# The product of gate and up kept in its PSUM bank instead of SBUF

### Which function is being tuned?

```python
def _L0_ffn_ref(x, gate_w, gate_z, gate_s, up_w, up_z, up_s, down_w, down_z, down_s):
    ...
    gate_proj = dequantize(gate_w, gate_s, gate_z, GROUP_SIZE, dt)
    up_proj = dequantize(up_w, up_s, up_z, GROUP_SIZE, dt)
    down_proj = dequantize(down_w, down_s, down_z, GROUP_SIZE, dt)
    gate = jax.nn.silu(jnp.dot(x, gate_proj))
    up = jnp.dot(x, up_proj)
    return jnp.dot(gate * up, down_proj)
```

### What does the change do?

The product is written over the gate's part of the PSUM bank instead of over silu(gate) in `fsg`. Its high part (ScalarE) and its low part (VectorE) are taken from the bank. The bank is therefore free for pass d + 2 when both parts of pass d are done, and `fsg` when the product is done; the semaphores follow.

```diff
+    def gate_part(d):
+
+        return bP[d % 2][:, :].rearrange("p (f u t) -> p f u t", f=2, u=2)[:, :, 0, :]
@@ gate_up(d), TensorE
                 if d >= 2:
-                    pe.wait_ge(S["act_sg"], d - 1)
-                    pe.wait_ge(S["dve_hv"], d - 1)
+                    pe.wait_ge(S["act_hh"], d - 1)
+                    pe.wait_ge(S["dve_hl"], d - 1)
@@ silu_hidden(d), ScalarE
                 if d >= 2:
-                    act.wait_ge(S["dve_hl"], d - 1)
+                    act.wait_ge(S["dve_hv"], d - 1)
@@ hidden_hi(d), ScalarE
-                act.activation(hf[:, 0, d % 2, :], fsg[:, d % 2, :], ACT.Copy).then_inc(S["act_hh"], 1)
+                act.activation(hf[:, 0, d % 2, :].rearrange("p (f t) -> p f t", f=2), gate_part(d), ACT.Copy).then_inc(S["act_hh"], 1)
@@ hidden(d) and hidden_lo(d), VectorE
             def hidden(d):
                 dve.wait_ge(S["act_sg"], d + 1)
-                v = fsg[:, d % 2, :].rearrange("p (f t) -> p f t", f=2)
-                dve.tensor_tensor(v, bP[d % 2][:, :].rearrange("p (f u t) -> p f u t", f=2, u=2)[:, :, 1, :], v, ALU.mult
+                up = bP[d % 2][:, :].rearrange("p (f u t) -> p f u t", f=2, u=2)[:, :, 1, :]
+                dve.tensor_tensor(gate_part(d), up, fsg[:, d % 2, :].rearrange("p (f t) -> p f t", f=2), ALU.mult
                                   ).then_inc(S["dve_hv"], 1)
...
-                dve.tensor_tensor(hf[:, 1, d % 2, :], fsg[:, d % 2, :], hf[:, 0, d % 2, :], ALU.subtract).then_inc(S["dve_hl"], 1)
+                hi, lo = (hf[:, part, d % 2, :].rearrange("p (f t) -> p f t", f=2) for part in range(2))
+                dve.tensor_tensor(lo, gate_part(d), hi, ALU.subtract).then_inc(S["dve_hl"], 1)
```

### Where does the old version spend its time?

The page is one execution under the profiler, slowest core; times in us unless marked ns, Lnnn a source line. Parts: engine busy times, 40 slices in busy tenths (PEclk is TensorE's granted clock), DMA queues, the critical chain, the costliest instruction groups (busy, mean ns, idle before and its releaser), DMA issues.

```text
span 486.9 us, 8595 instructions; the slowest of 8 cores (477.8 to 486.9 us)
## 1 busy us (share of the span) xinstructions
PE 438.5 (90%) x2867; PEld 241.7 (50%) x2914; DVE 396.0 (81%) x639; ACT 379.7 (78%) x610; POOL 373.6 (77%) x245
## 2 busy tenths in 40 slices
PE   0877897999899979999899999999999998969985
PEld 0633444455445544555445545554565554528662
DVE  3385686897999789989997968797888779985794
ACT  4664895897999599789968999799899889726331
POOL 5691682899599949996889699969989999964150
PEclk9988998999999989999989999999999999997999
DMA  7832373249352925283526453725535454244210
GB/s 212 239 102 103 101 227 92 88 133 272 95 176 93 295 89 174 89 293 96 175 88 226 139 174 128 227 92 175 194 114 172 135 174 122 85 161 160 85 45 22
DMA packets 24379, 71.33 MB, mean 146 GB/s; under 512 B 6147, under 2 KB 6957, under 8 KB 24336
## 3 DMA queue, kind: packets, MB, share of 16 engines
q1 hardware_dynamic: 24336, 70.78, 45.7%
HBM read 70.09 MB, written 0.67 MB: 145 GB/s over the span
## 4 chain that ended last, share of the span: by engine, by line
PE 49%; DVE 16%; ACT 10%; POOL 7%; issue 7%; DMA 7%; SPq 3%; POOLq 0%; ACTq 0%; DVEq 0%
PE bank L442 14%; PE bank L443 14%; PE bank L441 14%; DMA wst<-w_in 6%; DVE hid L1339 5%; POOL wr L1829 5%; PE bank L546 3%; ACT yhl L1028 2%; DVE yhl L1467 1%; ACT hid L936 1%; ACT wr L911 1%; DVE fst L1489 1%; PE bank L678 1%; POOL mh L1836 1%; DVE x2f L1386 1%
## 5 line engine op out<-in xcount | busy, mean ns | idle before, releaser
L1829 POOL TENSOR_TENSOR wr<-wst,wr 128x1024 bf16<-128x1024 f32 x104 | 223.9, 2170 | 23.4 <-ACT wr L911 23.4
L1339 DVE SCALAR_TENSOR_TENSOR hid<-bank,cparam,hid 128x511 f32<-128x511 f32 (+2 forms) x192 | 142.9, 746 | 32.2 <-ACT hid L936 27.6
L441 PE MATMUL bank<-hT,wr 128*128 128x512 bf16 (+1 forms) x310 | 113.2, 369 | 8.2 <-DVE hid L1339 5.5
L911 ACT ACTIVATE wr<-wst 128x1024 bf16<-128x1024 f32 x104 | 108.1, 1053 | 11.2 <-DMA wst<-w_in 8.4
L443 PE MATMUL bank<-hT,wr 128*128 128x512 bf16 (+1 forms) x318 | 115.7, 368 | 0.3
L442 PE MATMUL bank<-hT,wr 128*128 128x512 bf16 (+1 forms) x314 | 114.6, 369 | 0.5
L1845 POOL TENSOR_TENSOR x<-x2f,x 128x512 bf16<-128x512 f32 x48 | 55.6, 1159 | 39.9 <-ACT x L1009 39.8
L936 ACT ACTIVATE hid<-bank,cparam 128x512 f32<-128x512 f32 x64 | 49.6, 776 | 22.7 <-PE bank L443 22.4
L441 PEld LDWEIGHTS bank<-hT,wr 128*128 128x128 bf16 x320 | 31.8, 99 | 41.9 <-DVE hid L1339 8.1
L443 PEld LDWEIGHTS bank<-hT,wr 128*128 128x128 bf16 x320 | 31.7, 99 | 35.1 <-issue 1.9
L442 PEld LDWEIGHTS bank<-hT,wr 128*128 128x128 bf16 x320 | 31.7, 99 | 31.5 <-issue 1.6
(11 more groups left out here) (275 smaller groups left out, 939.0 us busy)
## 6 DMA issues: line engine op xcount, KB each, us to landing
wst<-w_in SPq DMA_DIRECT2D x72, 512.0 KB, 4.2
wst<-w_out SPq DMA_DIRECT2D x32, 512.0 KB, 3.7
fst<-wgu SPq DMA_DIRECT2D x8, 512.0 KB, 5.8
wst<-wgu SPq DMA_DIRECT2D x6, 512.0 KB, 4.0
fw<-sgu SPq DMA_DIRECT2D x4, 512.0 KB, 8.0
wst<-wdn SPq DMA_DIRECT2D x4, 512.0 KB, 3.9
fst<-wdn SPq DMA_DIRECT2D x3, 512.0 KB, 4.5
hid<-x SPq DMA_DIRECT2D x4, 256.0 KB, 3.7
```

What stands on the lines that cost most here:

```text
L441: pe.matmul(out_ap, a_hi, b_hi, start=first, stop=False)
L911: act.activation(wr[:, 0, n % RS, :], wst[:, r % RW, :], ACT.Copy).then_inc(S["act_Wh"], 1)
L1339: dve.scalar_tensor_tensor(out=o, in0=src, scalar=cparam[:, g, i, 3 - d:4 - d], in1=o, op0=ALU.mult, op1=ALU.add).then_inc(S["dve_tap"] if ...
L1829: pool.tensor_tensor(wr[:, 1, n % RS, :], wst[:, RAW_AT["unit", n] % RW, :], wr[:, 0, n % RS, :], ALU.subtract).then_inc(S["pool_Wl"], 1)
```

### What were the times without the change?

| what | value |
|---|---|
| median of 3 runs | 491.35 us (486.96 to 493.68) |
| profiled execution | 488.76 us; span of its slowest core 486.9 us |
| busy share of that core | PE 90%, DVE 81%, ACT 78%, POOL 77% |
| FFN passes in the span | about 440.8 to 481.3 us |
| pass 0 of gate and up, 440.8 to 446.1 | granted clock 0.50 to 443.0, then 0.57 |
| pass 2, 449.5 to 452.4 | granted clock 1.00 |
| product in `hidden` (line 1632), two beside GpSimd at 466.94 | 0.75 us |
| low part in `hidden_lo` (line 1637), x7 | 0.410 us least, 2.352 us most |

### Did it help?

Run time went up by 2.7%.

The changed kernel is slower: 503.88 us (median of 4 runs, 500.70 to 505.30) beside 490.56 us for the kernel before (median of 4). The ratio is 1.0273, with a 95% interval of 1.0218 to 1.0328. The profiled execution took 503.78 us, and its slowest core is core 0. A few runs fell in a slower state, in which a die has a lower clock: the medians here are of all runs and the ratios of the others alone, so two medians don't always give the ratio beside them.

A forecast was written before the change was run, and what follows sets the result against it. TensorE, with its matmuls in fixed order, was taken to set the pace in the last 47 us; waits of 3.1 + 0.9 + 0 + 3.8 = 7.8 us, all passed on, took 491.35 to 499.2 us, range 494.5 to 504.0.

The forecast's parts named there:

- two passes at the low clock: Feed-forward on TensorE: new gaps make the granted clock fall to 0.50; two such passes bring 504 us; slower by over 2%: 0.36.
- wait ahead of pass 2: TensorE, feed-forward: pass 2 waits for pass 0's low part, behind a 3.15 us subtract on VectorE; 3.1 us lost.
- wait ahead of pass 3: TensorE, feed-forward: pass 3 waits for pass 1's low part, which needs ScalarE behind pass 2; about 0.9 us lost.
- pass 4, with the wait for scales behind it: TensorE, feed-forward: pass 4 waits until 462.24 plus 0.41, ends at 465.6, still meets the scale matmul at 465.84; nothing lost.
- pass 5: TensorE, feed-forward: it could start at 468.4 but waits for pass 3's low part, at 471.78 plus 0.41; 3.8 us lost.
- the slow low part: VectorE, feed-forward: reading a bank, the low part takes 0.41 us beside GpSimd, where it took 2.35, or 2.69 for two.

### Why the prediction had the direction right and a sum that was too small by nearly half

The forecast was a slowdown of 7.8 us, to 499.2, with 494.5 to 504.0 as range. The time measured was 503.88 us, 13.3 above the kernel before and 0.12 below the top of the range. That it fell inside is in part luck: the top stood for two passes at the low clock and no wait ahead of pass 4, and what came was a wait there and somewhat less of the low clock. A slowdown of over 2%, which came, had been given a chance of 0.36, and a change within 2% one of 0.62.

**Main cause.** The bank of a pass of gate and up is now handed on by the low part of its hidden layer, and that operation stands in VectorE's list behind subtracts of weights (or, for pass 1, behind VectorE's product of pass 2). TensorE is in order and has no other work, so it idles ahead of passes 2, 3, 4 and 5 for 3.1, 0.8, 3.6 and 3.9 us, and then runs the whole or a part of passes 4 and 5 at 1.2 GHz. Two runs show it: the later waits alone, with the product left in SBUF, took 504.38 us (ratio 1.0335 to the kernel before, 1.0303 to 1.0368); the product in PSUM, with four banks in turn so that no pass waits, took 488.66 us (ratio 0.9994, 0.9963 to 1.0024).

On core 0, with the longest span, the terms come out like this, in us, rounded:

| term | predicted | measured |
|---|---|---|
| wait ahead of pass 2 | 3.1 | 3.3 |
| wait ahead of pass 3 | 0.9 | 0.8 |
| pass 4, with the wait for scales behind it | 0: a gap of 1.7, made good by that wait | 4.9: a gap of 3.64 and 2.6 of low clock, less 1.37 |
| pass 5 | 3.8 | 5.5: a gap of 3.88 and 1.6 of low clock |
| sum | 7.8 | 14.4 |

A pass at full clock lasts 3.07 us from the start of its first matmul to the end of its last; pass 4 lasted 5.71 and pass 5 4.69, which gives the 2.6 and 1.6. The 1.37 is what TensorE waited behind pass 4 for VectorE's scaled weights before (1.16 and 0.21 us), a wait that vanished since VectorE had time to get ahead. Of the 6.6 us that the sum lacked, 4.2 are the low clock, which had no term in it, and about 2.3 are the wait ahead of pass 4 (3.64 less 1.37, forecast as nothing).

**Passes 2 and 3** came out as forecast, step by step: the low part of pass 0 did wait behind a 3.15 us subtract, and then took 0.41 us itself. The wait ahead of pass 2 was put at 3.1 us, though 452.6 less 449.6 is 3.0; TensorE starts some 0.1 us behind the end of the low part, which gives the gap of 3.12, and the passes no longer overlap by 0.16 us, which gives the 3.3.

**Pass 4 is the step that failed.** I had written that the low part of pass 2 would end at 462.24 plus 0.41 us, which is 1.7 us behind the start of pass 4 before, and that pass 4 would lose nothing, as TensorE had to wait for scales behind it anyway. These are the two rows of TensorE in the kernel before, core 4 (line 441 is the first matmul of pass 4, line 678 the scales):

```profile
460.99 0.23 PE L441 MATMUL bank<-x1T,wr 128*128 128x128 bf16 x1
...
465.24 0.39 PE L678 MATMUL bank<-yout,pick_unit 63*128 63x512 bf16 x1 [1.16 <-DVE wst L1494]
```

The wait for the scales did vanish, but the gap was 3.64 us and not 1.7. The step took the slow low part as the only victim of GpSimd, and left the subtract in front of it at 1.22 us. The timelines of VectorE and of GpSimd in the kernel before, core 4, show how close a race this was (lines 1501 and 1910 are their subtracts for the low parts of weights):

```profile
461.11 1.22 DVE L1501 TENSOR_TENSOR hid<-fst,hid 128x1024 bf16<-128x1024 f32 x1
```

```profile
461.10 3.21 POOL L1910 TENSOR_TENSOR hid<-wst,hid 128x1024 bf16<-128x1024 f32 x1 [9.87 <-ACT hid L1092]
```

and the same two in the kernel after, core 0 (lines 1505 and 1915):

```profile
465.69 3.16 DVE L1505 TENSOR_TENSOR hid<-fst,hid 128x1024 bf16<-128x1024 f32 x1
```

```profile
465.64 2.12 POOL L1915 TENSOR_TENSOR hid<-wst,hid 128x1024 bf16<-128x1024 f32 x1 [13.89 <-ACT hid L1096]
```

Before, both started within 0.01 us, VectorE ran free and GpSimd was held (3.21 us for what took it 2.12 after), and then held the low part behind. After, GpSimd was 0.05 us ahead and VectorE's subtract was held for 1.9 us. The low part was cured of the hold, and the hold reached it anyway, one instruction earlier. The Trainium skill states this in "SBUF — State Buffer", section "Who interferes with whom": a VectorE instruction with two SBUF inputs contends with a GpSimd instruction that reads SBUF, the one issued first wins and the other blocks, while one with at most one SBUF input, outside VectorE's 2-port modes, doesn't contend. The traces agree on the hold, 3.16 against 1.22 us for the same subtract, and on the operand in the bank: the low parts of passes 3 and 4 took 0.75 us for the two from 481.21 on, within a GpSimd subtract from 480.19 to 483.28, and 2.69 us before. On who comes first they agree only where the starts lie 0.04 us or more apart; in the kernel before, the record of GpSimd starts 0.01 us ahead and VectorE still ran free. With GpSimd made to start second, the subtract was back at 1.22 us, the gap ahead of pass 4 fell from 3.64 to 1.70 us, which is the gap that the prediction had made good by the wait for scales, and the kernel took 498.03 us (ratio 1.0204, 1.0148 to 1.0261).

**The clock was in the prediction only as the way to a worse end, and this is the larger part of what the sum lacked.** It had said that two passes at the low clock bring 504 us; one pass and a part of another did run so on every core. Where the gaps were filled with matmuls that do nothing, passes 4 and 5 took 3.1 us each at a clock of 1.00 and the kernel 497.94 us (ratio 1.0214, 1.0167 to 1.0260). This was a term to be counted at something above zero rather than left outside the sum.

**Pass 5** had the gap that was forecast (3.9 against 3.8 us). What it lacked was the low clock behind that gap, 1.6 us on core 0 and 2.6 on four other cores, where pass 5 was slow throughout and pass 4 only in part. Moving the low part of pass 2 ahead of the weight subtracts removed pass 4's gap altogether, and the kernel still took 500.61 us, since the gap of 3.9 us ahead of pass 5 stayed and its low clock then lasted nearly through the pass.

### What carries over to other kernels?

A buffer that holds one step more is also freed one step later: before moving a value into a PSUM bank, find the place of its last reader in that engine's list, and what stands ahead of it there, and compare that with the moment when TensorE wants the bank. With two spare banks in turn, the move cost nothing here. A gap on TensorE costs more than its length when the clock falls behind it (4.2 us on top of 11.4 us of gaps here), so it belongs in the sum. When one instruction of a contended pair is cured, ask which neighbour takes the hold next; a start that differs by 0.05 us decided it here.

### What did the runs show of the hardware that was not expected?

- The order of two subtracts on VectorE and GpSimd hangs on hundredths of a microsecond. With the product in SBUF GpSimd's record starts 0.01 to 0.02 us ahead and VectorE is the one that runs free (kernel before, and the later waits alone, on all eight cores: 1.22 us for VectorE, 3.20 to 3.22 for GpSimd). With the product in PSUM and no other edit on that path it starts 0.04 to 0.05 us ahead and VectorE is held (kernel after, and with four banks or with the gaps filled, on all eight cores: 3.16 to 3.17 us for VectorE, 2.12 or 2.13 for GpSimd). ScalarE's copy, which comes earlier in the chain to GpSimd, takes 0.38 us from a bank and took 0.42 from SBUF at that place; that this is the source of the shift is only argued.
- The same gap doesn't always cost the same clock. Behind the gap of 3.12 us ahead of pass 2, no core lost the clock in the profiled execution of the changed kernel, and three of eight did in that of the kernel with the waits alone, where the pass then took up to 1.5 us longer. Behind a gap of 1.70 us ahead of pass 4, with GpSimd made to start second, three cores of eight still lost it for a part of the pass, and the pass took 4.7 us in place of 3.1.
